# A two-layer video network on eight cores: the order of work in the modulation turns of ScalarE and VectorE, and who stages and masks the first quads of the second convolution

## The chip, the cores and the metric

The kernel runs on 8 cores of one Trainium2 chip. Each core takes four frames of one clip and works alone; nothing is exchanged between cores. The metric is the device time in microseconds (us) of the slowest core.

## The reference, cut to what matters

The input `x` is 32 frames of 56x56 positions with 96 channels; eight frames make a clip.

```python
# layer 0
x = x + conv0(ln_c(x))          # focal modulation, below
x = x + ffn0(ln_t(x))           # 96 -> 384 -> 96, inputs of both products rounded to fp8, sums to fp16
# layer 1
u = ln_c(x)
x = x + ((conv5x5(u) * alpha + bias) * u + u)     # depthwise 5x5 over a frame
x = x + ffn1(ln_t(x))

def conv0(x):
    # over time: two depthwise convolutions with gelu, gated and summed, then their mean, then a product with w_ht
    mod_t = ctx_all_t @ w_ht + b_ht
    # over space: 3x3 and 5x5 depthwise with gelu, gated and summed, their mean, then a product with w_h
    q, ctx, gates = split(x @ w_f + b_f)
    mod = ctx_all @ w_h + b_h
    return (q * mod * mod_t) @ w_proj + b_proj
```

## The kernel before, in words

Positions lie on the partitions: a row pair of a frame is 112 positions (`POS`), there are 28 such units (`R`) and each holds the core's four frames. The feed-forward part counts 29 units (`UNITS`), since the last row pair is handled as two halves of two frames. Five stages follow each other.

- A, 0 to about 140 us: norm, transposes, the products with `w_f` and `w_ft`.
- B, to about 320 us: the depthwise convolutions over time and space, two channels at a time, as products with banded matrices.
- C, about 323 to 482 us: for each of the 28 units the modulation is finished, and the first feed-forward part and the statistics for layer 1 run some units behind, in the same turns.
- G, 482 to 541 us: the 5x5 convolution of layer 1 in 24 quads of four channels (`QUADS`), each as 12 products with banded matrices `g_w` and the normed data `g_x`.
- F1, to the end: the second feed-forward part and the stores.

No scheduler is in play: each engine has its own list of instructions, and every wait is a semaphore written out by hand. In stage C a function `turn(k, u)` on each engine issues one step of each of several units; the order in which it names them is the order in the engine's queue. Turn `k` works on these units:

- TensorE: transposes of the spatial context (`tr_s`, unit k, L690), the hidden product (`hid`, k-3, L672), the projection (`proj`, k-1, L723), transposes of the temporal context (`tr_t`, k, L699), transposes of the normed input of the feed-forward part (`tr_f`, k-2, L664), the two modulation products (`mod_s`, L708, and `mod_t`, L717, both k), the second feed-forward product (`y`, k-5, L681).
- ScalarE: copies out of PSUM (`y16` L905, `sT_c` L913, `h16` L891, `tT_c` L924, `xT_f` L883), the fp8 copy of the hidden units (`h8`, L899) for even units, and square roots (`sd_f`, `sd_d`, L306).
- VectorE: products with q and with the temporal modulation (`q_mod` L1148, `prod` L1153), reciprocals (`rstd_f`, `rstd_d`, L311), bias and relu in fp16 (`relu`, L1117, three instructions), the second bias (`yb`, L1141), statistics (`bn_d` and `bn_f`, L297), the residual (`c_res`, L1158), and the fp8 copy of the hidden units (`h8`, L1126) for odd units.
- GpSimd: `scale_f` (L319, writes `f_x`), `scale_d` (L1297 writes `d_mr`, L319 writes `second`), the residual of the feed-forward part (`res`, L1291) and `centre_f` (L315, writes `f_xn`).

Some links between them: `q_mod(n)` waits for `mod_s(n)`, `prod(n)` for `q_mod(n)` and `mod_t(n)`, `proj(n)` for `prod(n)`, and `mod_s(n+1)` for `q_mod(n)`. `scale_f(n)` on GpSimd waits for `rstd_f(n)`, and `tr_f(n)` on TensorE for `scale_f(n)`. `mod_t(n)` waits for `tT_c(n)`, and `tr_s(n+1)` too. `res(n)` waits for `yb(n)`, and `bn_d(n)` for `res(n)`.

Between C and G, TensorE issues 20 products on the identity to no end but to be busy (`keep_warm(X, WARM_G)`), and then waits. GpSimd masks the edges of the first quad's band matrices (`cut_edges`, L334) and stages the first quad's input (`g_x`, L1321), and then goes on, one quad ahead of TensorE, through all 24. There are three buffers of `g_x` (`BANDS`) and five of `g_w` (`G_BANDS`); the first five loads of `g_w` are issued in turns 3 to 7 of stage C. VectorE multiplies (`gated`, L1179) and adds (`g_add`, L1185).

Of the kernel before, what the change touches and what calls it, by code (L numbers as in the profile page):

```python
# [31 lines left out]
POS = 2 * W  # L32
# [36 lines left out]
def metaformer(nc, x, strips, frame_taps, weights, ffn_weights_in, constants, out):  # L69
# [112 lines left out]
    with ExitStack() as ctx:  # L182
# [149 lines left out]
        def cut_edges(w, blocks):  # L332
            cols = w[:, :, W - 2:W - 2 + W * blocks].rearrange("p c (k n) -> p c k n", n=W)[:, :, :, 0:EDGE]
            return nc.gpsimd.tensor_tensor(cols, cols, edges[:].unsqueeze(1).unsqueeze(1).to_broadcast([POS, 4, blocks, EDGE]), ALU.mult)  # L334

        BANDS_FROM = 22
        T_PART = ((0, 4), (4, TT))
# [6 lines left out]
        def rows_only(step):  # L344

            return lambda op, n, *h: step(op, n, *h) if n < R else None

        def layer(l, step):

            return lambda op, n, *h: step(lambda *a: op(l, *a), n, *h)  # L350
# [410 lines left out]
        def _(act):  # L761
# [164 lines left out]

            def turn(k, u):
                c, f = rows_only(u), layer(0, u)
                f(y16, k - 6)
                c(sT_c, k)  # L930
                f(h16, k - 3)
                c(tT_c, k)
                f(xT_f, k - 2)
                f(h8, k - 4)
                f(sd_f, k - 1)
                u(sd_d, k - 7)
            turns(UNITS, 0, 8, turn)
            after_C(act)
            act.wait_ge(s_bias1, 1)
# [20 lines left out]
        def _(dve):  # L960
# [198 lines left out]

            def turn(k, u):  # L1160
                c, f = rows_only(u), layer(0, u)
                c(prod, k - 1)
                f(rstd_f, k - 2)
                u(rstd_d, k - 8)
                f(relu, k - 4)
                f(yb, k - 6)
                u(bn_d, k - 7)
                c(c_res, k - 1)
                f(bn_f, k - 1)
                f(h8, k - 4)  # L1170
                c(q_mod, k)
            turns(UNITS, 0, 9, turn)
            after_C(dve)
# [8 lines left out]
            def g_add(i):  # L1182
                x_i = slabs[:, :, 4 * i:4 * i + 4].rearrange("p s g -> p g s")
                dve.wait_ge(g_mul, i + 1)
                nc.vector.tensor_tensor(x_i, ps[0:POS, G_PROD[i % 2], 0:4 * NS].rearrange("p (g s) -> p g s", g=4), x_i, ALU.add).then_inc(g_out, 1)  # L1185

            def turn(k, g):
                g(gated, k)
# [15 lines left out]
        def _(pool):  # L1204
# [50 lines left out]
            def turn(k, b):  # L1255
                if k % 2 == 0 and k + 4 < PAIRS:
                    cut_w0(k // 2 + 2)
                    cut_w1(k // 2 + 2)
                b(prod_t1, k + 1)
                b(prod_t2, k)  # L1260
# [32 lines left out]
            def scale_d(n):  # L1293
# [5 lines left out]
                pool.wait_ge(nD.centred, n + 1)  # L1299
                norm_scale(pool, nD, n, x_unit(n), xn1[:, slabs_of(n), :], frames(n))  # L1300

            def turn(k, u):
                f = layer(0, u)
                u(scale_f, k - 2)
                u(scale_d, k - 8)
                f(res, k - 6)
                u(centre_f, k - 1)
            turns(UNITS, 0, 9, turn)
            after_C(pool)

            def cut_gw(i):
                if i < QUADS:
                    pool.wait_ge(g_w_in[i % G_BANDS], 16 * (i // G_BANDS + 1))
                    cut_edges(g_w[:, i % G_BANDS], 5).then_inc(g_w_cut, 1)

            cut_gw(0)
            for i in range(QUADS):

                if i - BANDS + 1 > 0:
                    pool.wait_ge(g_mul, i - BANDS + 1)  # L1320
                nc.gpsimd.tensor_tensor(g_x[:, i % BANDS], xn1[:, :, 4 * i:4 * i + 4].rearrange("p s g -> p g s"),  # L1321
                                        d_mr[:].unsqueeze(1).to_broadcast([POS, 4, NS]), ALU.subtract).then_inc(g_x_in, 1)
                cut_gw(i + 1)
            after_G(pool)

            def turn(k, c):
# [75 lines left out]
```

## Time and profile before

| | us |
|---|---|
| three runs | 658.55, 652.66, 646.69; median 652.66 |
| the profiled execution, whole | 645.95 |
| its span, slowest core | 644.2 |
| spans of the eight cores | 642.4 to 644.2 |

The profile has one execution. Its rows name an engine, the line of the kernel, what is written and read, how often, the busy time and what ended the idle time ahead of it. PE is TensorE, PEld its weight loads, DVE is VectorE, ACT is ScalarE and POOL is GpSimd. Over the span PE is busy 90%, DVE 82%, ACT 72% and POOL 53%. In the timeline views the first column is the start and the second the time from the first start to the last end, so that of two instructions of one engine that follow at once the starts tell the cost better than the durations, which overlap a little.

### The profile page before, as it was taken

The numbers are of one execution on the slowest core, as the hardware profiler recorded it, in microseconds if no ns is written. First come the engines' busy times: TensorE is split into PE (matmuls) and PEld (weight loads), VectorE is DVE, ScalarE is ACT, GpSimd is POOL, SyncE is SP. The second block draws the span as 40 slices with busy tenths as digits, with TensorE's granted clock in tenths as the row PEclk, the third lists the DMA queues.
The fourth block names the chain that finished last, engine by engine and source line by source line (L and its number), as shares of the span: only waits on it lengthen the run. The fifth ranks groups of instructions, "written<-read, shape, count | busy, mean of one in ns | idle before, by whom it ended". The sixth has DMA issues, their size and how long they took to land. (4 is left out here: it accounts for less than half of the span.)

```text
span 644.2 us, 14942 instructions; the slowest of 8 cores (642.4 to 644.2 us)
## 1 busy us (share of the span) xinstructions
PE 582.2 (90%) x5048; PEld 498.7 (77%) x5048; DVE 529.5 (82%) x1432; ACT 460.8 (72%) x906; POOL 344.5 (53%) x414
## 2 busy tenths in 40 slices
PE   4999999999999999999999999999769995677874
PEld 4999988888888888888878877777569995354543
DVE  4767776469999999999968999999855667999996
ACT  3665665688888888888548888888732222898896
POOL 5333343245555555555624788888886762022245
PEclk9999999999999999999999999999869998666575
DMA  8655638337756556443029422222007991021223
GB/s 221 180 155 171 189 90 213 107 94 183 183 161 165 129 163 164 129 133 95 1 75 232 112 66 74 70 75 67 12 1 188 248 248 38 2 52 46 57 52 98
DMA packets 37065, 76.32 MB, mean 118 GB/s; under 512 B 16474, under 2 KB 25114, under 8 KB 36798
## 3 DMA queue, kind: packets, MB, share of 16 engines
q1 hardware_dynamic: 36990, 75.36, 44.1%
q8 instruction: 42, 0.69, 0.5%
q14 instruction: 33, 0.27, 0.1%
HBM read 65.71 MB, written 15.23 MB: 126 GB/s over the span
## 5 line engine op out<-in xcount | busy, mean ns | idle before, releaser
L1291 POOL TENSOR_TENSOR spat<-spat,f_y 112x384 f32<-112x384 f32 (+1 forms) x58 | 54.7, 944 | 75.2 <-DVE f_y L1141 75.2
L1235 POOL TENSOR_TENSOR p1t<-g1t,tgate 64x392 f32<-64x392 f32 x48 | 48.7, 1015 | 76.5 <-DVE acct L1066 70.7
L681 PEld LDWEIGHTS ps<-w2q,f_h 128*128 128x128 fp8e5 x672 | 43.4, 117 | 51.5 <-issue 33.7
L319 POOL TENSOR_TENSOR a_x<-a_x,st_rstd 112x768 f32<-112x768 f32 x28 | 41.2, 1471 | 64.1 <-DVE st_rstd L311 63.9
L681 PE MATMUL ps<-w2q,f_h 128*128 128x96 fp8e5 x672 | 50.7, 241 | 22.5 <-ACT f_y L905 20.0
L607 PE MATMUL ps<-g1s,b_w 112*112 112x108 f32 (+1 forms) x576 | 64.4, 261 | 0.3 <-DVE spat L1055 0.3
L607 PEld LDWEIGHTS ps<-g1s,b_w 112*112 112x112 f32 x576 | 63.6, 178 | 0.6 <-issue 0.6
L891 ACT ACTIVATE f_h<-ps 128x1344 f16<-128x1344 f32 (+1 forms) x49 | 60.9, 1243 | 0.7
L607 PE MATMUL ps<-g_x,g_w 112*112 112x108 f32 (+1 forms) x576 | 57.6, 262 | 2.0 <-issue 1.3
L607 PEld LDWEIGHTS ps<-g_x,g_w 112*112 112x112 f32 x576 | 57.0, 178 | 2.6 <-issue 2.6
L672 PE MATMUL ps<-f_xT,w1q 96*128 96x448 fp8e5 (+1 forms) x174 | 55.1, 437 | 3.3 <-ACT f_h L891 2.6
L553 PEld LDWEIGHTS ps<-w_all,a_xB 97*128 97x128 f32 x392 | 48.1, 191 | 11.3 <-issue 11.3
L306 ACT ACTIVATE st_rstd<-stats,cols 112x4 f32<-112x4 f32 (+2 forms) x115 | 31.8, 296 | 30.1 <-DVE stats L297 29.9
L297 DVE BATCH_NORM_STATS2 stats<-spat 112x6 f32<-112x192 f32 x168 | 51.7, 347 | 1.7 <-POOL spat L1291 0.7
L1117 DVE TENSOR_SCALAR f_h<-f_h,b1q 128x448 f16<-128x448 f16 (+1 forms) x147 | 51.0, 400 | 0.6 <-ACT f_h L891 0.4
L1072 DVE TENSOR_TENSOR second<-acct,ps 64x196 f32<-64x196 f32 x96 | 49.4, 515 | 0.7
L943 ACT ACTIVATE ps<-ps,cols,gate_in 112x448 f32<-112x448 f32 x24 | 16.7, 698 | 45.9 <-PE ps L607 45.9
L1245 POOL TENSOR_TENSOR p2t<-g2t,tgate 64x392 f32<-64x392 f32 x48 | 48.7, 1015 | 0.0
L553 PE MATMUL ps<-w_all,a_xB 97*128 97x99 f32 x392 | 47.6, 273 | 0.0
L1024 DVE TENSOR_TENSOR b_wt<-tmix,consts 128x512 f32<-128x512 f32 x48 | 33.7, 703 | 15.1 <-PE ps L599 14.7
L824 ACT ACTIVATE b_tx<-second 128x392 f32<-128x392 f32 x48 | 44.5, 928 | 0.0
L319 POOL TENSOR_TENSOR f_x<-f_xn,st_rstd 112x384 fp8e5<-112x384 f32 (+1 forms) x29 | 33.6, 1158 | 17.8 <-DVE st_rstd L311 17.7
(122 smaller groups left out, 1634.3 us busy)
## 6 DMA issues: line engine op xcount, KB each, us to landing
b_w<-strip_copies SPq DMA_DIRECT2D x24, 593.2 KB, 6.2
g_w<-strip_copies SPq DMA_DIRECT2D x24, 593.2 KB, 6.8
b_w<-strip_copies SPq DMA_DIRECT2D x24, 397.2 KB, 6.3
a_x<-in_x SPq DMA_DIRECT2D x28, 336.0 KB, 3.5
q_scratch<-a_q SPq DMA_DIRECT2D x28, 168.0 KB, 2.9
c_q<-q_scratch SPq DMA_DIRECT2D x28, 168.0 KB, 2.4
c_x<-in_x SPq DMA_DIRECT2D x28, 168.0 KB, 2.3
y<-spat SPq DMA_DIRECT2D x27, 168.0 KB, 2.7
```

The costliest lines, as they stand in the source:

```text
L297: op = nc.vector.bn_stats(stats[:, s.slot + n % s.depth, i, :], src[:, 2 * i:2 * i + 2, :].rearrange("p t c -> p c t"))
L319: nc.gpsimd.tensor_tensor(dst, src, wide(st_rstd[:, s.slot + n % s.depth, 0:count], count), ALU.mult, **cast).then_inc(s.normed, 1)
L553: mm = nc.tensor.matmul(ps[:, A_T[h], CG * (b - lo):CG * (b - lo) + CG], a_xB[:, n % 2, TP * b:TP * b + TP], wft[:, :], start=True, stop=True)
L607: mm = nc.tensor.matmul(o[:, lo:hi], w[:, POS * (1 - off):POS * (2 - off)], rhs[:, lo + off * OWN:hi + off * OWN], start=(i == 0), stop=(i ...
L672: mm = nc.tensor.matmul(ps[:, f_bank(l, n) + m, 0:POS * frames(n)], w1q[l][:, 128 * m:128 * m + 128], f_xT[:, n % DEPTH, 0:POS * frames(n) ...
L681: mm = nc.tensor.matmul(ps[:, F_Y, C * j:C * j + C], f_h8[:, n % 2, HALF * m + POS * j:HALF * m + POS * j + 128], w2q[l][:, m, :], start=( ...
L891: nc.scalar.activation(h16_slot(l, n), ps[:, f_bank(l, n):f_bank(l, n) + HB, 0:POS * frames(n)], ACT.Copy).then_inc(sF[l].h16, 1)
L1072: op = nc.vector.tensor_tensor(temp[0:OWNP, :, 2 * p + g], acct[0:OWNP, p % 2, g], ps[OWNP * g:OWNP * g + OWNP, B_TM[p % 3], 0:NT], ALU.add)
L1117: op = nc.vector.tensor_scalar(h16_slot(l, n)[:, m, :], h16_slot(l, n)[:, m, :], b1q[l][:, m:m + 1], 0.0, ALU.add, ALU.max)
L1235: nc.gpsimd.tensor_tensor(p1t[0:OWNP, p % 2], g1t[0:OWNP, p % 2], both(tgate[0:OWNP, 0]), ALU.mult).then_inc(b_p1t, 1)
L1245: nc.gpsimd.tensor_tensor(p2t[0:OWNP, p % 2], g2t[0:OWNP, p % 2], both(tgate[0:OWNP, 1]), ALU.mult).then_inc(b_p2t, 1)
L1291: nc.gpsimd.tensor_tensor(x_unit(n), x_unit(n), f_y[:, n % DEPTH, 0:frames(n)], ALU.add).then_inc(sF[l].out, 1)
```

## The change

Three edits. ScalarE's and VectorE's turns of stage C name the same steps in another order. VectorE stages the first three quads (`BANDS`) of `g_x` once stage C is over, and GpSimd begins with the fourth. GpSimd masks the bands of the first four quads (`EARLY_CUTS`) in the turns 31 to 34 of stage C, one at the end of each.

```diff
+        EARLY_CUTS = 4
+
+        def stage_g(engine, i):
+
+            return engine.tensor_tensor(g_x[:, i % BANDS], xn1[:, :, 4 * i:4 * i + 4].rearrange("p s g -> p g s"),
+                                        d_mr[:].unsqueeze(1).to_broadcast([POS, 4, NS]), ALU.subtract)
+
...
 # ScalarE, stage C
             def turn(k, u):
                 c, f = rows_only(u), layer(0, u)
+                c(sT_c, k)
                 f(y16, k - 6)
-                c(sT_c, k)
                 f(h16, k - 3)
                 c(tT_c, k)
+                u(sd_d, k - 7)
                 f(xT_f, k - 2)
+                f(sd_f, k - 1)
                 f(h8, k - 4)
-                f(sd_f, k - 1)
-                u(sd_d, k - 7)
...
 # VectorE, stage C
             def turn(k, u):
                 c, f = rows_only(u), layer(0, u)
+                u(rstd_d, k - 8)
+                f(rstd_f, k - 2)
                 c(prod, k - 1)
-                f(rstd_f, k - 2)
-                u(rstd_d, k - 8)
                 f(relu, k - 4)
-                f(yb, k - 6)
                 u(bn_d, k - 7)
                 c(c_res, k - 1)
+                f(yb, k - 6)
+                f(h8, k - 4)
                 f(bn_f, k - 1)
-                f(h8, k - 4)
                 c(q_mod, k)
             turns(UNITS, 0, 9, turn)
             after_C(dve)
...
 # VectorE, ahead of stage G
+            for i in range(BANDS):
+                stage_g(nc.vector, i).then_inc(g_x_in, 1)
...
 # GpSimd
+            def cut_gw(i):
+                pool.wait_ge(g_w_in[i % G_BANDS], 16 * (i // G_BANDS + 1))
+                cut_edges(g_w[:, i % G_BANDS], 5).then_inc(g_w_cut, 1)
+
             def turn(k, u):
...
                 u(centre_f, k - 1)
+                if UNITS + 2 <= k < UNITS + 2 + EARLY_CUTS:
+                    cut_gw(k - UNITS - 2)
             turns(UNITS, 0, 9, turn)
             after_C(pool)
-            cut_gw(0)
-            for i in range(QUADS):
-                if i - BANDS + 1 > 0:
-                    pool.wait_ge(g_mul, i - BANDS + 1)
-                nc.gpsimd.tensor_tensor(g_x[:, i % BANDS], ...).then_inc(g_x_in, 1)
-                cut_gw(i + 1)
+            for i in range(BANDS, QUADS):
+                pool.wait_ge(g_mul, i - BANDS + 1)
+                stage_g(nc.gpsimd, i).then_inc(g_x_in, 1)
+                if i + EARLY_CUTS - BANDS < QUADS:
+                    cut_gw(i + EARLY_CUTS - BANDS)
```

VectorE, one turn in the middle of stage C with an odd unit's `h8`, from `q_mod` to the instruction ahead of the next `q_mod`. Before (L1148 is `q_mod`, L1153 `prod`, L1141 `yb`, L1126 `h8`):

```order
L1148 TENSOR_TENSOR c_prod<-ps,c_q 96x448
L1153 TENSOR_TENSOR c_prod<-ps,c_prod 96x448
L311 RECIPROCAL st_rstd<-st_rstd 112x4 x2
L1117 TENSOR_SCALAR f_h_99<-f_h_99,b1q_62 128x448 x3
L1141 TENSOR_TENSOR f_y<-f_y,b2q_64 112x384
L297 BN_STATS stats<-spat 112x6 x2
L1158 TENSOR_TENSOR spat<-ps,c_x 112x4x96
L297 BN_STATS stats<-spat 112x6 x2
L1126 CAST f_h_100<-f_h_99 128x1344
```

The same turn now; line numbers have moved, L1155 is `q_mod`, L1160 `prod`, L1124 `relu`, L1165 `c_res`, L1148 `yb` and L1133 `h8`:

```order
L1155 TENSOR_TENSOR c_prod<-ps,c_q 96x448
L311 RECIPROCAL st_rstd<-st_rstd 112x4 x2
L1160 TENSOR_TENSOR c_prod<-ps,c_prod 96x448
L1124 TENSOR_SCALAR f_h_99<-f_h_99,b1q_62 128x448 x3
L297 BN_STATS stats<-spat 112x6 x2
L1165 TENSOR_TENSOR spat<-ps,c_x 112x4x96
L1148 TENSOR_TENSOR f_y<-f_y,b2q_64 112x384
L1133 CAST f_h_100<-f_h_99 128x1344
L297 BN_STATS stats<-spat 112x6 x2
```

The two reciprocals now stand between `q_mod` and `prod`, `yb` behind the residual, and the statistics of the feed-forward part behind the fp8 copy.

ScalarE, one turn without its `h8`. Before (L905 is `y16`, L913 `sT_c`, L891 `h16`, L924 `tT_c`, L883 `xT_f`):

```order
L905 ACTIVATE f_y<-ps 112x384
L913 ACTIVATE c_sT<-ps 99x448
L891 ACTIVATE f_h_99<-ps 128x1344
L924 ACTIVATE c_tT<-ps 96x7x4x16
L883 ACTIVATE f_xT<-ps 96x448
L306 ACTIVATE st_rstd<-stats,cols 112x4 x2
```

Now (L920 is `sT_c`, L912 `y16`, L898 `h16`, L931 `tT_c`, L890 `xT_f`):

```order
L920 ACTIVATE c_sT<-ps 99x448
L912 ACTIVATE f_y<-ps 112x384
L898 ACTIVATE f_h_99<-ps 128x1344
L931 ACTIVATE c_tT<-ps 96x7x4x16
L306 ACTIVATE st_rstd<-stats,cols 112x4
L890 ACTIVATE f_xT<-ps 96x448
L306 ACTIVATE st_rstd<-stats,cols 112x4
```

`y16` went behind `sT_c`, and one of the two square roots ahead of `xT_f`.

GpSimd, from the last units of stage C into stage G. Before (L1291 is `res`, L1297 and the L319 behind it `scale_d`, L334 a mask, L1321 the staging of a quad):

```order
L1291 TENSOR_TENSOR spat<-spat,f_y 112x2x96
L1297 TENSOR_TENSOR d_mr<-stats,st_rstd 112x2
L319 TENSOR_TENSOR second<-spat,st_rstd 112x192
L1297 TENSOR_TENSOR d_mr<-stats,st_rstd 112x2
L319 TENSOR_TENSOR second<-spat,st_rstd 112x192
L334 TENSOR_TENSOR g_w<-g_w,consts 112x4x5x4
L1321 TENSOR_TENSOR g_x<-second,d_mr 112x448
```

Now (L1301 is `res`, L1307 the `d_mr` of `scale_d`, L340 the staging, here that of the fourth quad):

```order
L1301 TENSOR_TENSOR spat<-spat,f_y 112x2x96
L334 TENSOR_TENSOR g_w<-g_w,consts 112x4x5x4
L1307 TENSOR_TENSOR d_mr<-stats,st_rstd 112x4
L319 TENSOR_TENSOR second<-spat,st_rstd 112x384
L1301 TENSOR_TENSOR spat<-spat,f_y 112x2x96
L334 TENSOR_TENSOR g_w<-g_w,consts 112x4x5x4
L1307 TENSOR_TENSOR d_mr<-stats,st_rstd 112x2
L319 TENSOR_TENSOR second<-spat,st_rstd 112x192
L1307 TENSOR_TENSOR d_mr<-stats,st_rstd 112x2
L319 TENSOR_TENSOR second<-spat,st_rstd 112x192
L340 TENSOR_TENSOR g_x<-second,d_mr 112x448
```

Masks now stand inside the last turns of stage C, and none between the last `scale_d` and the staging; three stagings have left the queue for VectorE's.

## Rows read from the trace of the kernel before

**Rows 1.** Busy time of each engine in the full turns of stage C

```profile
core 2: us, PE busy (x) PEld busy (x) DVE busy (x) ACT busy (x) POOL busy (x), PEclk, DMA share, GB/s
349.00:453.00 104.00, 100.97 (x1014) 81.75 (x1013) 95.56 (x284) 90.56 (x158) 86.47 (x102) 1.00 0.32 85
```

**Rows 2.** Who waited for whom, 349 to 453 us: total, times, longest

```profile
POOL f_x L319 <- DVE st_rstd L311: 12.5, 22, 1.6
...
PE ps L664 <- POOL f_x L319: 3.0, 10, 0.3
```

**Rows 3.** Timeline of TensorE, 380 to 394 us: start, us, idle before

```profile
380.98 0.36 PE L664 MATMUL ps<-ident,f_x 112*128 112x112 fp8e5 x4 [0.30 <-POOL f_x L319]
...
384.24 0.94 PE L723 MATMUL ps<-w_all,c_prod 97*112 97x96 f32 x8
...
385.59 0.36 PE L664 MATMUL ps<-ident,f_x 112*128 112x112 fp8e5 x4
...
386.59 0.92 PE L717 MATMUL ps<-c_tT,w_all 97*96 97x448 f32 x2
...
388.99 1.03 PE L723 MATMUL ps<-w_all,c_prod 97*112 97x96 f32 x8
...
390.90 0.36 PE L664 MATMUL ps<-ident,f_x 112*128 112x112 fp8e5 x4 [0.31 <-POOL f_x L319]
```

**Rows 4.** Timeline of VectorE, 383 to 392 us

```profile
383.63 1.38 DVE L1117 TENSOR_SCALAR f_h<-f_h,b1q 128x448 f16<-128x448 f16 x3
...
386.84 0.84 DVE L1126 CAST f_h<-f_h 128x1344 fp8e5<-128x1344 f16 x1
387.60 0.61 DVE L1148 TENSOR_TENSOR c_prod<-ps,c_q 96x448 f32<-96x448 f32 x1
388.31 0.62 DVE L1153 TENSOR_TENSOR c_prod<-ps,c_prod 96x448 f32<-96x448 f32 x1
388.86 0.23 DVE L311 RECIPROCAL st_rstd<-st_rstd 112x4 f32<-112x4 f32 x2
389.00 0.80 DVE L1117 TENSOR_SCALAR f_h<-f_h,b1q 128x448 f16<-128x448 f16 x3
389.72 0.35 DVE L1141 TENSOR_TENSOR f_y<-f_y,b2q 112x384 f16<-112x384 f16 x1
389.99 0.62 DVE L297 BATCH_NORM_STATS2 stats<-spat 112x6 f32<-112x192 f32 x2
390.52 0.54 DVE L1158 TENSOR_TENSOR spat<-ps,c_x 112x384 f32<-112x384 f32 x1
391.10 0.62 DVE L297 BATCH_NORM_STATS2 stats<-spat 112x6 f32<-112x192 f32 x2
```

**Rows 5.** Timeline of GpSimd, the same stretch

```profile
383.81 0.83 POOL L319 TENSOR_TENSOR f_x<-f_xn,st_rstd 112x384 fp8e5<-112x384 f32 x1 [0.23 <-DVE st_rstd L311]
...
389.19 1.57 POOL L319 TENSOR_TENSOR f_x<-f_xn,st_rstd 112x384 fp8e5<-112x384 f32 x1 [0.82 <-DVE st_rstd L311]
```

**Rows 6.** Timeline of ScalarE, the same stretch

```profile
383.44 0.49 ACT L905 ACTIVATE f_y<-ps 112x384 f16<-112x384 f32 x1
383.87 0.54 ACT L913 ACTIVATE c_sT<-ps 99x448 f32<-99x448 f32 x1
384.44 1.29 ACT L891 ACTIVATE f_h<-ps 128x1344 f16<-128x1344 f32 x1
385.79 0.54 ACT L924 ACTIVATE c_tT<-ps 96x448 f32<-96x448 f32 x1
```

**Rows 7.** Timeline of all engines where stage C ends, 475 to 483 us

```profile
475.57 5.97 PE L505 MATMUL ps<-consts 128*128 128x128 f32 x40
...
480.47 0.32 POOL L334 TENSOR_TENSOR g_w<-g_w,consts 112x80 f32<-112x80 f32 x1 [0.23 <-POOL second L319]
480.75 1.34 POOL L1321 TENSOR_TENSOR g_x<-second,d_mr 112x448 f32<-112x448 f32 x1
...
482.24 1.01 PE L607 MATMUL ps<-g_x,g_w 112*112 112x112 f32 x8 [0.70 <-POOL g_x L1321]
```

**Rows 8.** Groups by line and shape, 480 to 545 us

```profile
L1185 DVE TENSOR_TENSOR spat<-ps,spat 112x448 f32<-112x448 f32 x24 | 23.6, 986 | 0.0
```

More of the change, by code:

```diff
@@ L1307, in turn @@
                 u(centre_f, k - 1)
+                if UNITS + 2 <= k < UNITS + 2 + EARLY_CUTS:
+                    cut_gw(k - UNITS - 2)
             turns(UNITS, 0, 9, turn)
             after_C(pool)
[L1311 to L1314, printed above, removed]
-            cut_gw(0)
-            for i in range(QUADS):
-                if i - BANDS + 1 > 0:
-                    pool.wait_ge(g_mul, i - BANDS + 1)
-                nc.gpsimd.tensor_tensor(g_x[:, i % BANDS], xn1[:, :, 4 * i:4 * i + 4].rearrange("p s g -> p g s"),
-                                        d_mr[:].unsqueeze(1).to_broadcast([POS, 4, NS]), ALU.subtract).then_inc(g_x_in, 1)
-                cut_gw(i + 1)
+            for i in range(BANDS, QUADS):
[3 more added lines that the diff above has]
+                    cut_gw(i + EARLY_CUTS - BANDS)
             after_G(pool)
```

## The prediction, made before the changed kernel was run

> **What bounds the kernel now.** I read busy time by stretch first, then the waits of stage C, then the timelines of one pair of turns, engine by engine, and last the end of stage C. The full turns run from 349 to 453 us: 21 turns in 104.0 us, 4.95 us each, at full TensorE clock (granted 1.00, the 2.4 GHz level) [rows 1]. TensorE is busy 101.0 of the 104, VectorE 95.6, ScalarE 90.6 and GpSimd 86.5, so by this view TensorE bounds the stage. That is not the whole of it. `tr_f` starts at 380.98, 385.59 and 390.90 [rows 3]: the turns are 4.61 and 5.31 us long, in pairs of 9.92. The short turn is TensorE with nothing to wait for; the long one loses 0.70 us. In it `tr_f` waits for GpSimd's `f_x`, ten times in this stretch [rows 2], and the projection comes 4.75 us after the last one (384.24 to 388.99) instead of 4.61, so 0.1 of the loss is VectorE's late `prod`. The wait for `f_x` shows as 0.31 us only because the ends of matmuls are modelled; by the starts it is 0.5 or so.
>
> Why is `f_x` late? GpSimd waits for the reciprocal, 22 times and 12.5 us in all [rows 2]. In the long turn VectorE first makes its fp8 copy (386.84), then `q_mod` (387.60), `prod` (388.31), and only then the reciprocals (388.86) [rows 4]. `f_x` starts at 389.19, and takes 1.57 us instead of 0.83 [rows 5], because VectorE's relu began at 389.00 and the two do not run together: in the other turn `f_x` at 383.81 took its 0.83 us and the relu 1.38 instead of 0.80 [rows 4, 5]. One of the two loses about 0.6 to 0.7 us in every turn.
>
> **The change part by part.**
>
> *Reciprocals ahead of `prod`.* From `q_mod` to `prod` there are 0.71 us between starts, from `prod` to the next instruction 0.55, for the same shape [rows 4]. The difference, 0.16, is the wait of `prod` for its own input. The reciprocals cost 0.14 between starts (388.86 to 389.00). They fit into that gap: `prod` is no later and VectorE's turn 0.14 shorter. The reciprocal for `f_x` is done about 0.5 us earlier. In the long turn `f_x` would start near 388.6 rather than 389.19, and ahead of the relu, so it takes 0.83 and ends near 389.4 instead of 390.76. TensorE wants it at about 390.4. The wait of `tr_f` goes, with more than half a microsecond to spare.
>
> *What that costs the relu.* Now `f_x` is first in both turns. Counted from the start of `q_mod`, `f_x` runs from about 0.96 (0.62 for the second reciprocal, 0.33 from there to GpSimd, as 388.86 to 389.19) to 1.79; the relu comes at 0.71 + 0.55 = 1.26. Full blocking costs 1.79 - 1.26 = 0.53; the nearest row, 1.38 against 0.80, gives 0.58; and since an instruction's last part overlaps the next one's start it may be as little as 0.35. I take 0.45, in every turn, where before it was 0.58 in every second one.
>
> The Trainium skill (SBUF — State Buffer, "Who interferes with whom") says of VectorE and GpSimd that whichever issues first holds their common ports for its whole instruction, and the other is stopped, not slowed. By that rule the cost is the full 0.53, and the sum below would be 0.16 less for a pair. The trace agrees with the rule in both directions: one of 0.83 and 1.57, and one of 0.80 and 1.38.
>
> *VectorE's turn.* Starts in [rows 4] give: `q_mod` 0.71, `prod` 0.55, relu 0.72, `yb` 0.27, first statistics 0.53, residual 0.58, second statistics about 0.54, together 3.90, and 0.76 for the fp8 copy in every second turn. A pair is 7.80 + 0.76 + two blocks: 9.26 with 0.35, 9.46 with 0.45, 9.72 with 0.58. TensorE's pair is 2 x 4.61 = 9.22. So TensorE and VectorE come out almost level, and VectorE by a little the longer. I take 9.46 for the pair.
>
> *`yb` and the second statistics later.* `yb` behind the residual comes 1.1 us later, and so does GpSimd's `res`; in turns with the fp8 copy `res` must then let that copy (0.76) pass, and `centre_f` follows it. Counted in the same way: `yb` at about 3.4, `res` 3.8 to 4.7 (5.3 with the copy), `centre_f` to 5.5 (6.1), so that the next `f_x` starts up to 0.3 us later than its reciprocal allows. TensorE wants it 3 us after `q_mod`, and it ends by 2.2. Cost nothing; the cover is some 0.8 us.
>
> *ScalarE.* `y16` filled the time in which `sT_c` waited for its transposes: 383.44 to 383.87 [rows 6]. Behind `sT_c` it takes its 0.43 us from the chain `sT_c`, `h16`, `tT_c`, `mod_t`. `h16` would start at 383.87 + 0.43 + 0.43 = 384.73 instead of 384.44; `tT_c` 1.20 to 1.29 later at 385.93 to 386.02, and its end at 386.47 to 386.56. `mod_t` started at 386.59 [rows 3]. Before, `tT_c` ended 0.26 us ahead of it; now the slack is 0.03 to 0.12, a semaphore's time. From both sides: 0, or 0.43 - 0.26 = 0.17 us in each turn, 21 x 0.17 = 3.6 us. I take 0. The square roots for layer 1 go ahead of `xT_f` and those for the feed-forward part ahead of `h8`; their users are one turn away.
>
> *Sum for the turns.* 9.92 - 9.46 = 0.46 us for a pair, 10.5 pairs: 4.8 us. The ends are 0.20 x 10.5 = 2.1 and 0.70 x 10.5 = 7.4.
>
> *From C to G.* Before, mask (0.32) and staging (1.34) follow the last norm, from 480.47, and the first product starts at 482.24 [rows 7]. Now the mask is gone from there and VectorE stages. There is no row of that staging on VectorE. Bounds: 0.62, the 448-wide product with an operand in PSUM [rows 4], and 1.34, GpSimd's own [rows 7]; the nearest is `g_add`, 448 wide with the same strides over channels, 0.99 [rows 8]. I take 0.9. Ahead of it the four masks have moved into the last turns, where GpSimd runs nearly without a break: of two of them (2 x 0.32, less 0.15 of idle time) I count 0.47 on the path. So `g_x` is ready 0.32 + (1.34 - 0.9) - 0.47 = 0.29 us earlier, some 0.1 more for the gap of 0.23 ahead of the mask. The busy products end at 481.54 (475.57 + 5.97) and allow no more than 0.65 of gain. I take 0.4, from -0.3 to 0.65. The second and third stagings (0.9 each) are ahead of TensorE, which takes 2.5 us for a quad, and GpSimd's fourth and its masks still wait for what they waited for. No DMA moves: loads of `g_w` wait for TensorE, and the first five are long in.
>
> Total: 4.8 + 0.4 = 5.2 us. Stage G and F1 only shift. On the profiled execution that is 645.95 - 5.2 = 640.8. The median of the runs shown, 652.66, lies 6.7 above that execution, and what is off in such runs is nothing that the change touches; I forecast 652.66 - 5.2, about 647.5.
>
> **The rivals.**
>
> *Slower: a second GpSimd instruction gets in among the relus.* `scale_d`'s large instruction, 0.36 us behind `f_x`, arrives at about 2.1, while the relus, pushed back by `f_x`, now run until 2.3 to 2.5. Three short instructions leave two seams, and in [rows 4, 5] `f_x` did get in 0.18 us after the first relu's start. Each such entry costs 0.58. If it happens in every turn the block is 0.45 + 0.58, the pair 7.80 + 0.76 + 2.06 = 10.62, and the stage 0.70 x 10.5 = 7.4 us slower: 652.66 + 7.4 - 0.4 = 659.7. It decides where the block passes 0.68 us (8.56 + 2 x 0.68 = 9.92). For it: the overlap is there by the count. Against: in the long turn `f_x`, come 0.19 us after the first relu, had to wait for all three.
>
> *ScalarE's chain becomes the limit.* If `tT_c` holds `mod_t` up by 0.17 us in each turn, and VectorE's late turns cannot be laid over it, the pair is 9.46 + 0.34 = 9.80, the gain 0.12 x 10.5 + 0.4 = 1.7: 651.0. For it: the slack comes out at next to nothing. Against: the two waits mostly cover one another.
>
> *The turns do not change.* The wait of `tr_f` is replaced by one for `prod`, and only the step to G is left: 652.3. Against: `prod` isn't later by the rows.
>
> *TensorE's bound is reached.* Pairs of 9.22 give 7.4 + 0.65: 644.6.
>
> **How the numbers follow.** The forecast (gain between 2 and 7 us) gets 0.55, TensorE's bound 0.1, ScalarE's chain 0.15, no change in the turns 0.1, the slower rival 0.1. About 2% is what a measurement of this kernel can tell from no change, 13 us here. No case reaches it by itself on the fast side (8 us at most), and the slower rival stays at 1.1%; beyond that there are only the spread of the runs (646.69 to 658.55) and what I have not seen. Faster by over 2%: 0.05. Slower by over 2%: 0.03. The range goes from 639 (TensorE's bound, and a median that falls nearer to the profiled execution) to 656.
>
> **What would show it.** Right: turns of one length near 4.7 us instead of 4.6 and 5.3, no wait of `tr_f` for `f_x`, `f_x` at 0.83 and the relus at 1.1 to 1.4 in every turn, no idle time of TensorE ahead of L717, and the first product of stage G within 0.65 us of before, counted from the last norm. Wrong: relus of two kinds with some near 1.9 us; ScalarE's `tT_c` ended just ahead of `mod_t` with turns above 4.8; `f_x` still stretched to 1.57.

## The result, and the profile after

The changed kernel takes 645.27 us against 647.56 for the kernel before (medians of 20 runs each); the ratio is 0.9963, with a 95% interval of 0.9947 to 0.9979. By the ratio that is 2.4 us, between 1.4 and 3.4, in the direction that was forecast and a little under half of the 5.2 us. The profiled execution's slowest core spans 641.5 us, where it was 644.2. Some executions of every kernel here take longer at a lower granted clock on some cores; the ratios leave them out, and of the profiled ones only that of the stage G part below is such a one, on one core.

A core's stages can be told apart by a few starts in its trace. The table gives them for the profiled executions: from the first `tr_s` of unit 0 to the first of unit 27 (27 turns), from there to the end of the last norm, from there to the first product of stage G. The last column counts the turns, over all eight cores and the full part of the stage, in which the three relus together took over 1.85 us.

| kernel | 27 turns, least / median / most | last turns, median | to stage G, median | long relus, of |
|---|---|---|---|---|
| before | 129.05 / 129.47 / 129.51 | 27.63 | 2.00 | 0 of 168 |
| changed | 126.30 / 126.65 / 129.54 | 27.47 | 1.21 | 27 of 176 |

So the median core gained 2.8 us in the turns, 0.2 in the last turns and 0.8 in the step to stage G, and the turns spread over 3.2 us from core to core, where they had spread over 0.5. The time is that of the slowest core, so a core with many long relus can take back what the others gain.

Busy time of each engine in the full turns of the changed kernel, slowest core, as [rows 1]:

```profile
core 1: us, PE busy (x) PEld busy (x) DVE busy (x) ACT busy (x) POOL busy (x), PEclk, DMA share, GB/s
349.00:452.00 103.00, 100.58 (x1016) 82.45 (x1012) 101.22 (x281) 84.58 (x157) 82.72 (x102) 1.00 0.30 84
```

VectorE was busy 95.6 of 104 us and is now busy 101.2 of 103, the time in which GpSimd stops it counted as busy. The rows below show it without a pause in the long turn: it is the limit there, and TensorE in the short one.

TensorE in one pair of turns, as [rows 3] (L671 is `tr_f`, L730 the projection, L724 `mod_t`):

```profile
386.01 0.36 PE L671 MATMUL ps<-ident,f_x 112*128 112x112 fp8e5 x4
386.21 0.97 PE L715 MATMUL ps<-c_sT,tmix 100*96 100x112 f32 x8
387.01 0.94 PE L724 MATMUL ps<-c_tT,w_all 97*96 97x448 f32 x2
...
389.55 1.03 PE L730 MATMUL ps<-w_all,c_prod 97*112 97x96 f32 x8
390.41 0.74 PE L706 MATMUL ps<-consts,second 96*96 96x96 f32 x7
390.99 0.36 PE L671 MATMUL ps<-ident,f_x 112*128 112x112 fp8e5 x4
```

`tr_f` follows the transposes at once (390.41 to 390.99, 0.58 us; it was 1.05 in the long turn, 389.85 to 390.90) and waits for `f_x` no more. The long turn is 4.98 instead of 5.31, and what is left of it lies ahead of the projection.

VectorE in the same pair (L1148 is now `yb`, L1124 the relus, L1133 the fp8 copy, L1155 `q_mod`, L1160 `prod`), as [rows 4]:

```profile
386.11 0.84 DVE L1148 TENSOR_TENSOR f_y<-f_y,b2q 112x384 f16<-112x384 f16 x1
386.87 0.85 DVE L1133 CAST f_h<-f_h 128x1344 fp8e5<-128x1344 f16 x1
387.64 0.61 DVE L297 BATCH_NORM_STATS2 stats<-spat 112x6 f32<-112x192 f32 x2
388.17 0.60 DVE L1155 TENSOR_TENSOR c_prod<-ps,c_q 96x448 f32<-96x448 f32 x1
388.69 0.22 DVE L311 RECIPROCAL st_rstd<-st_rstd 112x4 f32<-112x4 f32 x2
388.87 0.62 DVE L1160 TENSOR_TENSOR c_prod<-ps,c_prod 96x448 f32<-96x448 f32 x1
389.42 1.36 DVE L1124 TENSOR_SCALAR f_h<-f_h,b1q 128x448 f16<-128x448 f16 x3
...
391.68 0.34 DVE L1148 TENSOR_TENSOR f_y<-f_y,b2q 112x384 f16<-112x384 f16 x1
```

GpSimd beside it (L1301 is `res`), as [rows 5]:

```profile
384.24 1.37 POOL L319 TENSOR_TENSOR f_x<-f_xn,st_rstd 112x384 fp8e5<-112x384 f32 x1
...
385.91 0.82 POOL L319 TENSOR_TENSOR second<-spat,st_rstd 112x384 f32<-112x384 f32 x1
387.02 1.43 POOL L1301 TENSOR_TENSOR spat<-spat,f_y 112x384 f32<-112x384 f32 x1 [0.29 <-DVE f_y L1148]
388.42 0.83 POOL L315 TENSOR_TENSOR f_xn<-spat,stats 112x384 f32<-112x384 f32 x1
389.32 0.83 POOL L319 TENSOR_TENSOR f_x<-f_xn,st_rstd 112x384 fp8e5<-112x384 f32 x1
...
390.47 0.98 POOL L319 TENSOR_TENSOR second<-spat,st_rstd 112x384 f32<-112x384 f32 x1
```

Three things stand there. The reciprocals fit between `q_mod` and `prod`, whose starts are still 0.70 us apart. `f_x` blocks the relu at 389.42 (1.36 us) but in the other turn waits for it itself (384.24, 1.37). And `yb` at 386.11 takes 0.84 us instead of 0.34: `second` has been running since 385.91.

The same two engines in a turn of 5.57 us of the same core:

```profile
369.56 2.00 DVE L1124 TENSOR_SCALAR f_h<-f_h,b1q 128x448 f16<-128x448 f16 x3
371.49 0.60 DVE L297 BATCH_NORM_STATS2 stats<-spat 112x6 f32<-112x192 f32 x2
372.02 0.53 DVE L1165 TENSOR_TENSOR spat<-ps,c_x 112x384 f32<-112x384 f32 x1
```

```profile
369.46 0.83 POOL L319 TENSOR_TENSOR f_x<-f_xn,st_rstd 112x384 fp8e5<-112x384 f32 x1
...
370.61 0.82 POOL L319 TENSOR_TENSOR second<-spat,st_rstd 112x384 f32<-112x384 f32 x1
```

```profile
372.70 0.96 PE L724 MATMUL ps<-c_tT,w_all 97*96 97x448 f32 x2 [0.40 <-DVE spat L1165]
```

Here both `f_x` and `second` ran in full while the relus were under way, and the three took 2.00 us. TensorE waits for it through the residual: `mod_t` writes the bank that `c_res` reads (L1165), and `c_res` stands behind the relus.

The cost of such a turn can be read from the spread. In the profiled executions of four kernels (the changed one, the same once more, and two of those below, "both turns only" and "VectorE's turn, square roots moved"), a core with two turns of long relus takes 126.3 us for its 27 turns, with three 127.0, with four 127.6, with five 128.3, with six 128.9, with seven 129.5 and with eight 130.2, and no core lies more than 0.1 us off these. One more such turn is 0.64 us.

The step to stage G, slowest core, as [rows 7]:

```profile
479.09 0.50 POOL L319 TENSOR_TENSOR second<-spat,st_rstd 112x192 f32<-112x192 f32 x1
479.19 2.23 PE L512 MATMUL ps<-consts 128*128 128x128 f32 x17
...
479.73 2.64 DVE L340 TENSOR_TENSOR g_x<-second,d_mr 112x448 f32<-112x448 f32 x3 [1.06 <-POOL second L319]
...
481.26 1.54 PE L614 MATMUL ps<-g_x,g_w 112*112 112x112 f32 x14
```

And the staging by engine:

```profile
L340 POOL TENSOR_TENSOR g_x<-second,d_mr x21: 1344/1364/1389, 485.4 to 535.1; 112x448 f32<-112x448 f32 x21
L340 DVE TENSOR_TENSOR g_x<-second,d_mr x3: 928/942/945, 479.7 to 481.4; 112x448 f32<-112x448 f32 x3
```

A staging on VectorE is 0.94 us. On this core the products that only keep TensorE busy end at about 481.4, after the first staging is done (479.73 + 0.94 = 480.67), and the step is 1.7 us; on six of the eight cores it is 1.2.

### The profile page after: what moved, and what is told of

Same layout as the page of the kernel before. It is cut to its first block and busy times, and to the rows that moved or that the text cites. A ratio compares the mean times of both kernels' runs of the same rounds, so it can differ in the third digit from the quotient of the medians.

```text
span 641.5 us, 14941 instructions; the slowest of 8 cores (637.5 to 641.5 us)
## 1 busy us (share of the span) xinstructions
PE 584.0 (91%) x5048; PEld 501.1 (78%) x5048; DVE 539.9 (84%) x1435; ACT 455.4 (71%) x906; POOL 335.5 (52%) x411
## 5 line engine op out<-in xcount | busy, mean ns | idle before, releaser
L1301 POOL TENSOR_TENSOR spat<-spat,f_y 112x384 f32<-112x384 f32 (+1 forms) x58 | 59.8, 1032 | 91.7 <-DVE f_y L1148 91.7
L319 POOL TENSOR_TENSOR a_x<-a_x,st_rstd 112x768 f32<-112x768 f32 x28 | 41.1, 1469 | 64.6 <-DVE st_rstd L311 64.5
L306 ACT ACTIVATE st_rstd<-stats,cols 112x4 f32<-112x4 f32 (+2 forms) x115 | 34.5, 300 | 43.1 <-DVE stats L297 42.6
L898 ACT ACTIVATE f_h<-ps 128x1344 f16<-128x1344 f32 (+1 forms) x49 | 60.9, 1243 | 0.1
L1124 DVE TENSOR_SCALAR f_h<-f_h,b1q 128x448 f16<-128x448 f16 (+1 forms) x147 | 57.4, 443 | 0.5 <-ACT f_h L898 0.4
L997 DVE COPY second<-ps 128x396 f32<-128x396 f32 (+1 forms) x56 | 29.1, 520 | 16.7 <-PE ps L560 13.8
```

What stands on the lines that cost most here:

```text
L898: nc.scalar.activation(h16_slot(l, n), ps[:, f_bank(l, n):f_bank(l, n) + HB, 0:POS * frames(n)], ACT.Copy).then_inc(sF[l].h16, 1)
L1124: op = nc.vector.tensor_scalar(h16_slot(l, n)[:, m, :], h16_slot(l, n)[:, m, :], b1q[l][:, m:m + 1], 0.0, ALU.add, ALU.max)
L1301: nc.gpsimd.tensor_tensor(x_unit(n), x_unit(n), f_y[:, n % DEPTH, 0:frames(n)], ALU.add).then_inc(sF[l].out, 1)
```

## The experiments

All ratios are to the kernel before, in the same batch.

| kernel | ratio, 95% interval | 27 turns, least / median / most | long relus, of |
|---|---|---|---|
| both turns only | 1.0002, 0.9982 to 1.0023 | 127.61 / 128.90 / 130.17 | 48 of 176 |
| stage G part only | 0.9990, 0.9973 to 1.0007 | 129.06 / 129.48 / 129.54 | 0 of 168 |
| VectorE's turn only | 1.0111, 1.0072 to 1.0150 | 134.14 / 134.73 / 136.61 | 85 of 168 |
| ScalarE's turn only | 1.0011, 0.9987 to 1.0035 | 130.54 / 130.55 / 130.57 | 0 of 176 |
| `yb` early | 1.0020, 0.9997 to 1.0043 | 129.67 / 129.70 / 129.74 | 13 of 168 |
| reciprocals only | 1.0035, 1.0016 to 1.0053 | 131.49 / 131.50 / 131.53 | 0 of 168 |
| without `second` | 0.9872, 0.9848 to 0.9896 | 122.31 / 122.32 / 122.33 | 0 of 176 |
| `bn_d` ahead of the relu | 1.0038, 1.0023 to 1.0053 | 130.43 / 130.47 / 130.51 | 0 of 176 |
| `second` waits for the relu | 0.9936, 0.9914 to 0.9957 | 125.74 / 125.75 / 125.78 | 0 of 176 |
| the same, `bn_f` ahead of `yb` | 1.0068, 1.0041 to 1.0096 | 133.73 / 133.76 / 133.84 | 72 of 168 |
| VectorE's turn, square roots moved | 0.9974, 0.9948 to 1.0000 | 126.36 / 128.23 / 130.20 | 44 of 176 |
| changed kernel again | 0.9985, 0.9951 to 1.0019 | 126.34 / 127.61 / 128.89 | 33 of 176 |

**The parts of the change.** Both turns without the part at stage G:

```diff
 # kernel before, ScalarE's and VectorE's turn(k, u) as in the changed kernel
-                f(y16, k - 6)
-                c(sT_c, k)
+                c(sT_c, k)
+                f(y16, k - 6)
...
```

> Both turns in the new order, the step to stage G as before. Theory: the turns of stage C carry most of the gain. In the changed kernel they are 4.65 and 4.95 us in pairs (before 4.62 and 5.31), with a turn of 5.57 here and there, so 27 turns should take 126.3 to 129.5 us on a core (before 129.1 to 129.5), and the time should be 1.5 to 2 us below before. Rival: the gain is in the step to stage G alone; then the time is that of before within 0.5 us.

The time did not move, though the median core's turns took 0.6 us less. 48 turns had long relus, against 27 in the changed kernel's first profile, and the worst core's turns took longer than any did before. The expectation of 1.5 to 2 us of gain failed. The rival's time came, within 0.5 us of before, but its reason is not shown: the turns did change, and the next kernel shows that the step to stage G is not worth 2.4 us.

The part at stage G alone:

```diff
 # changed kernel, both turns as before
-                c(sT_c, k)
-                f(y16, k - 6)
+                f(y16, k - 6)
+                c(sT_c, k)
...
```

> Only the staging on VectorE and the early masks, both turns as before. Theory: from the end of the last norm to the first product of stage G 1.2 us instead of 2.0, the last turns longer by what the masks cost (0.3 to 0.5 us) or not at all, 27 turns at 129.1 to 129.5 us; the time 0.3 to 0.8 us below before. Rival, that this step is the whole gain: 2.4 us below before.

The step is 1.22 us, 0.8 less, and the last turns 27.92, 0.3 more, which is the masks' cost. The net, 0.5 us, fits the ratio, whose interval is wider than that. The two parts add up to 0.5 us by their ratios and the whole to 2.4; the intervals of the three, 1 to 1.3 us to either side, don't tell how much of this gap is real.

VectorE's turn alone:

```diff
 # kernel before, VectorE
+                u(rstd_d, k - 8)
+                f(rstd_f, k - 2)
                 c(prod, k - 1)
-                f(rstd_f, k - 2)
-                u(rstd_d, k - 8)
                 f(relu, k - 4)
-                f(yb, k - 6)
                 u(bn_d, k - 7)
                 c(c_res, k - 1)
+                f(yb, k - 6)
+                f(h8, k - 4)
                 f(bn_f, k - 1)
-                f(h8, k - 4)
```

> Only VectorE's turn in the new order. Theory: VectorE is the limit and ScalarE's order does nothing, so the turns are as in the kernel with both orders: pairs of 9.6 us, 27 turns in 126.3 to 129.5 us. Rival: ScalarE's y16 behind sT_c costs up to 0.17 us in each turn; then this kernel has shorter turns than the one with both, up to 3.6 us over the stage.

Neither came: the kernel is 1.1% slower than before, and 27 turns take 5 us more. Half of the turns have long relus. Two that follow each other, VectorE and then GpSimd:

```profile
402.76 1.95 DVE L1117 TENSOR_SCALAR f_h<-f_h,b1q 128x448 f16<-128x448 f16 x3
...
407.80 2.10 DVE L1117 TENSOR_SCALAR f_h<-f_h,b1q 128x448 f16<-128x448 f16 x3
```

```profile
402.61 0.83 POOL L319 TENSOR_TENSOR f_x<-f_xn,st_rstd 112x384 fp8e5<-112x384 f32 x1
...
403.76 0.82 POOL L319 TENSOR_TENSOR second<-spat,st_rstd 112x384 f32<-112x384 f32 x1
...
407.80 0.83 POOL L319 TENSOR_TENSOR f_x<-f_xn,st_rstd 112x384 fp8e5<-112x384 f32 x1
...
408.94 0.82 POOL L319 TENSOR_TENSOR second<-spat,st_rstd 112x384 f32<-112x384 f32 x1
```

This is the slower rival of the prediction, at work in half of the turns. ScalarE in the same stretch:

```profile
401.57 0.49 ACT L306 ACTIVATE st_rstd<-stats,cols 112x4 f32<-112x4 f32 x2 [1.68 <-DVE stats L297]
```

VectorE's statistics come later now. ScalarE reaches its square roots 1.7 us ahead of them and stands there in every second turn (10 times, 13.3 us in the full turns), with `y16`, `sT_c` and `h16` of the next turn behind in its queue. ScalarE's turn alone:

```diff
 # kernel before, ScalarE
+                c(sT_c, k)
                 f(y16, k - 6)
-                c(sT_c, k)
                 f(h16, k - 3)
                 c(tT_c, k)
+                u(sd_d, k - 7)
                 f(xT_f, k - 2)
+                f(sd_f, k - 1)
                 f(h8, k - 4)
-                f(sd_f, k - 1)
-                u(sd_d, k - 7)
```

> Only ScalarE's turn in the new order. Theory: with VectorE as before the pair stays at 9.92 us and 27 turns at 129.1 to 129.5. Rival, ScalarE's chain is at its limit: mod_t (L717) comes later in the short turn, which grows from 4.62 to as much as 4.79, and the time is 1 to 3 us above before.

27 turns take 1.1 us more on every core, and none of it where the rival said: the short turns stay at 4.62 us, and the long ones go to 5.2 and 5.6. So `y16` behind `sT_c` did not hold `mod_t` up in the short turns. Which of ScalarE's moves lengthens the long ones was not tested. Alone, then, each of the two orders lengthens the turns, and together they shorten them.

**Which half of ScalarE's order does it.** VectorE's new turn, and of ScalarE's only the square roots:

```diff
 # kernel with VectorE's turn only, ScalarE
                 f(y16, k - 6)
                 c(sT_c, k)
                 f(h16, k - 3)
                 c(tT_c, k)
+                u(sd_d, k - 7)
                 f(xT_f, k - 2)
+                f(sd_f, k - 1)
                 f(h8, k - 4)
-                f(sd_f, k - 1)
-                u(sd_d, k - 7)
```

> VectorE's turn in the new order, and of ScalarE's only the square roots moved: sd_d ahead of xT_f, sd_f ahead of h8; y16 stays ahead of sT_c; the step to stage G as before. Theory: VectorE's order alone was slow (134.7 us for 27 turns) because the reciprocals waited for square roots behind ScalarE's h8; with these moved it is as with both full orders, 127 to 130 us. Rival: y16 behind sT_c is what made the difference; then it stays at 133 us or more.

It is the square roots: 128.23 us instead of 134.73, and with VectorE's new order `y16` ahead of `sT_c` or behind it makes no difference that can be seen: core by core, the turns take the same time in both kernels for the same number of long relus (128.2 to 128.3 us with five, 130.1 to 130.2 with eight).

**What blocks what.** Nothing but the reciprocals moved:

```diff
 # kernel before, VectorE
+                u(rstd_d, k - 8)
+                f(rstd_f, k - 2)
                 c(prod, k - 1)
-                f(rstd_f, k - 2)
-                u(rstd_d, k - 8)
```

> The kernel before with nothing but the two reciprocals moved ahead of prod. Theory: this alone puts f_x ahead of the relu in every turn and lets scale_d arrive among the relus; with ScalarE's order as before that happens in half of the turns (relu 2.0 us), so the turns are no shorter than before and may be longer: 27 turns at 129 to 134 us. Rival: it is the later yb and the later statistics that made VectorE's turn alone slow; then this kernel is faster than before by 2 to 4 us.

The time is in the expected range (131.5), but the reason given was wrong in part: no relus of 2.0 us, but 1.1 to 1.2 in nearly every turn. The step that the prediction took for the core of the gain costs 2 us by itself. Its trace has the reciprocals waiting for the square roots, 7.9 us in ten turns:

```profile
PEld ps L723 <- DVE c_prod L1153: 10.6, 19, 0.6
...
DVE st_rstd L311 <- ACT st_rstd L306: 7.9, 10, 0.8
```

With the reciprocals ahead of it, `prod` now waits with them, and the projection with `prod`. So the reciprocals' new place needs the square roots early. In the kernel with all of VectorE's turn this same wait is rarer, two to four times on a core and 1.5 to 3.1 us in the full turns; there ScalarE's own wait for the statistics, shown above, stands beside it. Where the square roots were moved the reciprocals' wait is gone on all cores. How the 6.5 us divide between the two, and the long relus that go from 85 to 44, was not measured.

`yb` back behind the relus:

```diff
 # changed kernel, VectorE
                 f(relu, k - 4)
+                f(yb, k - 6)
                 u(bn_d, k - 7)
                 c(c_res, k - 1)
-                f(yb, k - 6)
```

> The changed kernel with yb back behind the relu, all else as changed. Theory: the longer turns of the changed kernel (4.95 us) are long because yb, which reads two tiles of SBUF, meets GpSimd's large scale_d instruction and takes 0.85 instead of 0.35 us; behind the relu it does not, and the turns come down to 4.65 to 4.7 throughout, but for those in which scale_d gets in among the relus; 27 turns in 124 to 126 us where the changed kernel has 126.3 to 129.5. Rival: yb costs nothing where it stands, as the prediction had it, and the turns stay at 4.65 and 4.95.

Missed: the full turns are 5.05, nearly all of them. The reason was wrong too. Behind the relus `yb` does not get clear of `second`: it is 0.34 us in one turn and 0.98 in the next (over 0.9 in 51 of 164 full turns), and in 13 turns `second` got in among the relus instead, which then took 1.99. Core 7:

```profile
403.66 1.33 DVE L1124 TENSOR_SCALAR f_h<-f_h,b1q 128x448 f16<-128x448 f16 x3
404.92 0.98 DVE L1148 TENSOR_TENSOR f_y<-f_y,b2q 112x384 f16<-112x384 f16 x1
405.82 0.61 DVE L297 BATCH_NORM_STATS2 stats<-spat 112x6 f32<-112x192 f32 x2
406.35 0.53 DVE L1165 TENSOR_TENSOR spat<-ps,c_x 112x384 f32<-112x384 f32 x1
```

```profile
404.70 0.98 POOL L319 TENSOR_TENSOR second<-spat,st_rstd 112x384 f32<-112x384 f32 x1
```

```profile
407.03 0.96 PE L724 MATMUL ps<-c_tT,w_all 97*96 97x448 f32 x2 [0.21 <-DVE spat L1165]
```

Here `yb` stands ahead of `c_res`, `mod_t` waits for `c_res`, and so each block of `yb` reaches TensorE. `f_x` also blocks the relus in both turns of a pair, 1.33 us each, where the changed kernel has 1.36 and 0.81.

GpSimd's large instruction of `scale_d` cut to one channel:

```diff
 # changed kernel, GpSimd
-                norm_scale(pool, nD, n, x_unit(n), xn1[:, slabs_of(n), :], frames(n))
+                norm_scale(pool, nD, n, x_unit(n)[:, :, 0:1], xn1[:, slabs_of(n), 0:1], frames(n))
# and norm_scale takes its factor in the same width
```

> The changed kernel with GpSimd's large scale_d instruction (written to second) cut to one channel, so that the convolution of layer 1 reads data that are not normed and the output is not the reference's. Theory: without it nothing gets in among the relus and yb is free: no relu above 1.4 us, yb 0.35, pairs at TensorE's 9.24 to 9.35, 27 turns in 123 to 125 us. Rival: the long turns of 4.95 and 5.57 come from ScalarE or from the order of the statistics; then they stay.

Every full turn is 4.62 us on all cores and 27 turns take 122.3. `yb` is short again:

```profile
L1149 DVE TENSOR_TENSOR f_y<-f_y,b2q x22: 338/344/374, 352.0 to 448.9; 112x384 f16<-112x384 f16 x22
```

In the changed kernel, slowest core, it was

```profile
L1148 DVE TENSOR_TENSOR f_y<-f_y,b2q x20: 339/347/898, 351.8 to 445.0; 112x384 f16<-112x384 f16 x20
```

The relus are unchanged, 1.4 and 0.8 in turn, so TensorE bears the block by `f_x` without loss. It is `second`, meeting `yb` or the relus, that makes turns longer than TensorE's 4.62. The cut also takes 0.8 us of work off GpSimd in each turn, but VectorE does not wait for GpSimd in the long turns shown above; what `second` takes from it there is the 0.5 us of `yb`, or the 0.6 of an entry among the relus.

`bn_d` ahead of the relus, `yb` right behind them:

```diff
 # changed kernel, VectorE
                 c(prod, k - 1)
+                u(bn_d, k - 7)
                 f(relu, k - 4)
-                u(bn_d, k - 7)
+                f(yb, k - 6)
                 c(c_res, k - 1)
-                f(yb, k - 6)
```

> The changed kernel with bn_d ahead of the relu and yb right behind it. Theory: f_x now runs beside prod and bn_d, which do not block it or wait for it, and is over when the relu comes, so the first block of 0.6 us goes; what is left is scale_d, which arrives among the relus. Turns of 4.62 to 4.7 where it waits, 5.2 where it gets in; 27 turns in 124 to 127 us. Rival: the sum of blocks is what counts, wherever they fall, and the stage is as in the changed kernel.

Missed too. The turns are 4.62 and 5.48, and `tr_f` waits for `f_x` again, 5.6 us in eight turns:

```profile
PE ps L671 <- POOL f_x L319: 5.6, 8, 0.7
```

**The entry between relus, taken away.** The changed kernel with one more wait:

```diff
 # changed kernel, GpSimd, scale_d(n)
                 pool.wait_ge(c_trt, row_of(n) + 1)
                 pool.wait_ge(nD.centred, n + 1)
+                if n + 4 < UNITS:
+                    pool.wait_ge(sF[0].relu, n + 5)
                 norm_scale(pool, nD, n, x_unit(n), xn1[:, slabs_of(n), :], frames(n))
```

> The changed kernel, with GpSimd's large scale_d instruction waiting for the relu of the same turn. Theory: the turns of 5.57 us are those in which it gets in between two relus; now it can't, so there is no relu of 2.0 us on any core, every pair is 4.65 and 4.95, 27 turns take 126.3 us on all eight cores, and the time, that of the slowest core, is 1.5 to 3 us below that of the changed kernel in the same batch. Rival: the wait holds GpSimd up, TensorE waits for f_x again and the turns get longer; then 128 us or more.

As expected: no long relu in 176, 27 turns in 125.74 to 125.78 on all eight cores, and a time of 0.9936 of before, where the changed kernel had 0.9985 in this batch and 0.9963 in the first. It has the lowest ratio of the kernels that leave no work out; its interval touches the changed kernel's in the same batch (0.9914 to 0.9957 against 0.9951 to 1.0019), so the stage's times show the gain more firmly than the total does. GpSimd pays for it with 0.67 us of waiting in every second turn, which nobody needs:

```profile
386.90 0.83 POOL L319 TENSOR_TENSOR f_x<-f_xn,st_rstd 112x384 fp8e5<-112x384 f32 x1
...
388.58 0.82 POOL L319 TENSOR_TENSOR second<-spat,st_rstd 112x384 f32<-112x384 f32 x1 [0.67 <-DVE f_h L1124]
```

The turns are still 4.66 and 4.96. Against the 4.62 of the kernel without `second`, with no entries left, that 0.34 in the long turn is the price of the blocked `yb`.

To take that away too, `bn_f` was put ahead of `yb`, so that `yb` comes when `second` is over:

```diff
 # kernel with the wait, VectorE
                 c(c_res, k - 1)
+                f(bn_f, k - 1)
                 f(yb, k - 6)
                 f(h8, k - 4)
-                f(bn_f, k - 1)
```

> As the one with the wait, and VectorE's bn_f ahead of yb and h8. Theory: yb lost 0.5 us in every second turn to scale_d; behind bn_f it comes when that is over, so the turn of 4.95 becomes 4.62 to 4.7 and 27 turns take 122.5 to 124 us. Rival: the later yb delays GpSimd's res and centre_f, and f_x with them, and TensorE waits; then the turns stay at 4.9 or above.

The rival was right that it gets worse, though not by way of `tr_f`. `yb` is 0.34 again, but `res` waits 0.93 us for it, and then `centre_f` and `f_x` come later:

```profile
405.44 0.89 POOL L1301 TENSOR_TENSOR spat<-spat,f_y 112x384 f32<-112x384 f32 x1 [0.93 <-DVE f_y L1148]
406.28 0.86 POOL L315 TENSOR_TENSOR f_xn<-spat,stats 112x384 f32<-112x384 f32 x1
407.22 0.83 POOL L319 TENSOR_TENSOR f_x<-f_xn,st_rstd 112x384 fp8e5<-112x384 f32 x1
```

```profile
406.54 1.89 DVE L1124 TENSOR_SCALAR f_h<-f_h,b1q 128x448 f16<-128x448 f16 x3
```

`f_x` at 407.22 comes 0.7 us after the first relu and lands between the second and the third; with `centre_f` still running when the relus start, they are blocked twice.

**The changed kernel once more**, to see whether the long relus belong to the program:

> The changed kernel once more. Theory: whether scale_d gets in among the relus is decided by tens of nanoseconds and differs between cores and executions; here again some cores have turns of 5.57 us and some have none but the first, 27 turns at 126.3 to 129.5 us, other cores than the last time; time 0.3 to 0.5% below before. Rival: the pattern is fixed by the program; then the same cores have the same turns.

33 of 176, with turns from 126.34 to 128.89, and not on the same cores: core 6 had 129.54 in the first profile and 128.28 here, core 7 had 126.32 and 128.88. The ratio, 0.9985, has an interval that reaches 1. So the first set of executions gives a gain of 0.2 to 0.5%, the second anything from a loss of 0.2% to a gain of 0.5%. Whether the entries make the difference between the sets is not shown, since they are known only for the profiled executions.

## Why the prediction was right and wrong, point by point

- *The wait of `tr_f` for `f_x` goes.* Right: gone from the waits of the changed kernel.
- *The reciprocals fit ahead of `prod`.* Right in the changed kernel, but only since ScalarE's square roots were moved as well. The prediction dismissed those ("their users are one turn away"). They were worth 6.5 us of 27 turns (134.73 to 128.23), the largest effect of one step that was measured, and the reciprocals alone cost 2 us. That the change as a whole had them was right; that they cost and bring nothing was not.
- *The relu is blocked for 0.45 us in every turn.* It is blocked for 0.55 in one turn (1.36 against 0.81) and not at all in the other, where `f_x` comes just after the first relu and waits. Two wrong halves: 0.55 for a pair where 0.90 was forecast. That this made up for most of the next point is luck.
- *`yb` and the statistics later: cost nothing.* This is the step that failed. The prediction followed what `yb` releases, and not what it meets: `second`, in every second turn, 0.5 us on VectorE and 0.34 on TensorE. With the relus as they are, VectorE's pair is 8.56 + 0.55 + 0.5 = 9.61, and 4.65 + 4.95 = 9.60 was measured, where 9.46 was forecast. Over 10.5 pairs that is 1.5 us: the turns without long relus bring 3.4 us where 4.8 was forecast.
- *The slower rival, priced at a chance of 0.1 and as happening in every turn.* The mechanism is real, and it is neither all nor nothing: in 15 and 19% of the changed kernel's turns and 27% with the turns alone, 0.64 us each. In the first profile the cores have two to seven such turns, the one with seven takes 3.2 us more than those with two, and the slowest of eight cores sets the time. The 4.8 us of the prediction, which counted 21 of the turns, are reached by no core even in 27; the best core of each profile gives 129.05 and 126.30, 2.75 us less.
- *`y16` behind `sT_c`: 0.* Right beside VectorE's new turn, where its place makes no difference. Why ScalarE's turn alone costs 1.1 us stays open.
- *The step to stage G: 0.4 us.* The single parts were near: staging 0.94 (0.9), masks 0.3 (0.47), step 0.8 less, net 0.5. The 0.3 is from the kernel with this part alone; in the changed kernel's two profiles the last turns came out 0.2 shorter and 0.3 longer than before.
- *Left out altogether:* `mod_t` waits for `c_res`. With that link in the sum, the place of `yb` ahead of `c_res` or behind it would have had a price on both sides.
- *What would show it.* The sign for right, turns of one length near 4.7 us, did not come: they are 4.65 and 4.95. A sign for wrong, relus of two kinds with some near 1.9 us, did.
- The total, 5.2 us, was 2.4. The sign held, and the case with the most weight, a gain between 2 and 7 us, holds the 2.4 but not the whole interval, which begins at 1.4. That the time forecast, 647.5, lies so near the 645.27 measured is luck: it stands on a median of three, 652.66, and the kernel before has 647.56 over twenty. From there the same 5.2 us give 642.4, 2.9 us too fast instead of 2.2 too slow.

Not settled: why the share of entries was higher without the part at stage G (48, and 44 with only the square roots moved) than with the whole change (27 and 33). The full turns are the same but for `y16`; four executions can't tell chance from a cause.

## What to carry to other kernels

When a step is moved on VectorE, look at what GpSimd runs at its new place, not only at who waits for it: here the fp16 relus and `yb`, with two inputs in SBUF, were stopped by it or stopped it. Where short instructions of VectorE follow each other with a long one of GpSimd pending, one semaphore that holds GpSimd back can take the chance out of the time, as it did here without costing any, which matters most when the slowest of eight cores counts. Try the parts of a reordering alone as well: here each of two orders alone made the turns longer, and only together did they make them shorter.

## What the runs showed of the hardware

How narrow the entry between relus is had not been expected. In the changed kernel `second` came 1.05 us after the start of the first relu where it got in (370.61 against 369.56, relus 2.00) and at the same distance to 0.01 us where it waited (390.47 against 389.42, relus 1.36). Over all cores and the full turns of that trace, it got in in 18 of 39 cases at 1.05 us and in 1 of 33 at 1.06. The recorded starts do not give a rule for other places, though. Over the fourteen traces, counted from the start of the second relu, `f_x` waited in all of 466 cases at 0.10 to 0.13 us ahead of it and in all of 68 at 0.07 to 0.08, got in in all of 122 at 0.05, and waited again in 273 of 315 at 0.03 to 0.04. Which of the two engines goes first can so hang on 0.01 us, less than the starts differ from one turn to the next, and a trace of one core does not tell it for the others.

The Trainium skill (SBUF — State Buffer, "Who interferes with whom") says that issue order decides who blocks, and that a VectorE instruction with two SBUF inputs contends with a GpSimd one that reads SBUF. The `yb` of 0.84 us beside `second`, against 0.34, agrees with the second. The relus agree with the first as far as either side can be the one that waits: 1.36 us for the relus in one turn, 1.37 for `f_x` in the other.
